# A decoder layer on one core: batches in one line of stages instead of a loop, value tiles turned in pairs by a transposing DMA

## The chip, the core and the metric

The program runs on one core of a Trainium2 chip. The profile names the engines of that core PE (TensorE: matrix products and, through them, transposes; PEld is its loading of weights), DVE (VectorE), ACT (ScalarE), POOL (GpSimd) and SP (SyncE, which here only issues DMA transfers). Each engine runs its own list of instructions in order and waits on semaphores for the others. The metric is the device time of one launch in microseconds, median of three runs. "Granted clock" is the TensorE clock that the throttle allowed, 1 being full speed.

## What is computed

Two batches of 1024 rows of 2048 numbers go through three residual steps, each behind a layer norm without weights:

```python
# xn = layernorm(x); 4 heads of 512; signs and scales from bv_q, bv_k, bv_v
scores = einsum('bthd,bshd->bhts', Q, K) * HD ** -0.5
attn   = where(causal, sigmoid(scores * 4.0), 0.0)          # no softmax
x = x + einsum('bhts,bshd->bthd', attn, V)                  # V = xn * v_bind
# crossing: both sides quantised to 0..255 with scale s and zero z
x = x + matmul(fake_quant(layernorm(x), s1, z1), fake_quant(ctx, s2, z2))
# FFN: h = layernorm(x); a router picks the top 8 of 512 slots,
# their values through two thin matrices, times a gate
u    = log1p(var(h)) / mean(log1p(var(h))) * 0.5 + sigmoid(gelu(h @ Wu1.T + bu1) @ Wu2.T) * 2.5
x    = x + gate(u) * (softmax(picked scores) @ aux_values[picked] @ Wvd.T @ Wvu.T)
```

`ctx` is 2048 x 2048 for each batch. The mean of the logarithm in `u` runs over all rows of both batches.

## The kernel before

**Tiles and stages.** A tile is 128 rows; a batch has eight (`NT`), the two have sixteen. Numbers in float32 are fed to PE as a high and a low float16 part, so each matrix product of the attention and the FFN is three products (high x high, high x low, low x high). First come the weights: DVE and ACT cut six blocks (four of `Wu1`, `Wq` and `Wvu`) into high and low parts that POOL's queue stores to DRAM, and PE multiplies the slot values with `Wvd` (the products `m1`). Then each engine runs a hardware loop over the two batches, `Fori(0, B)`, and behind it the FFN over sixteen tiles.

**One turn of the loop.** x is loaded, counted (`count`, L1017, the statistics of 512 columns), normalised. For each of four heads ACT normalises a tile's 512 columns into `xn` (L503), copies it to the value tile `V` as the high part, DVE subtracts it for the low part (L1039), PE turns `V` tile by tile into `QT` (`turn`, L704), DVE makes the keys `KT` from `QT` (`keys`: L1050 twice and L1051 once for each of four chunks). Then `scores` (L719), ACT's sigmoid and high part (L519, L523), DVE's low part and mask (L1058), `values` (L733), and `attended`: DVE multiplies by the value sign and scale (L1070) and adds to the residual. For the crossing, rows are quantised on ACT and DVE (`quant_x`), turned by PE (`turn_x`, L742) and summed by PE (`row_sums`, L753). `ctx` comes in four stripes of 512 columns, each in four pieces: loaded by SP, scaled by ACT (L528), rounded and clipped by DVE (L1084, L1087). `add_rows` adds the sixteen row blocks of a stripe to one (L1094 to L1097), `col_sums` (L760) sums that over the rows on PE, and `product` (L766) makes one tile of one stripe, 16 matmuls, which `crossed` (L1132, L1136) scales and adds to the residual. The rows go to DRAM and are read back for the FFN.

**What sets the order.** Nothing is scheduled: every engine's list is written out by hand, waits included. The loop ends with the order in which PE goes:

```python
                for t in range(NT + 2):
                    ...
                    if t >= 2:
                        product(0, t - 2)
                for s in range(1, NS):
                    col_sums(s)
                    for t in range(NT):
                        product(s, t)
```

and DVE's for stripes 1 to 3 has `if t == 5: add_rows(s + 1)` behind `crossed(s, t)`. In the FFN a tile is normalised on DVE (L1229), cut into parts by ACT (L598) and POOL (L444), turned by two transposing DMAs of SP's queue (L347, L349), projected by PE (L811 to L820), and finished on DVE, ACT and POOL (L446).

## Time and profile before

| | |
|---|---|
| three runs, us | 1219.11, 1227.5, 1239.72; median 1227.5 |
| profiled execution | 1222.46 us, of which its span is 1220.7 |
| PE busy | 987.0 us, 81% of the span |
| DVE, ACT, POOL busy | 919.7 (75%), 505.4 (41%), 179.8 (15%) us |
| mean granted clock of PE | 0.942 |
| DMA | 143.19 MB, mean 117 GB/s |

Busy is the time in which an engine worked on an instruction, over the whole span; an engine that is busy 81% of the time may still set the time alone in one stage and wait in another, which the stretches shown further down tell apart. The matmul ends are modelled, so a busy PE isn't necessarily at its peak rate. The rest of the run beside the span, 1.8 us, is what lies around the program.

### The profile page before, as it was taken

What the parts mean: (1) busy time and instruction counts of PE and PEld (TensorE: products, weight loads), DVE (VectorE), ACT (ScalarE), POOL (GpSimd) and SP (SyncE); (2) the same over time, 40 slices, a digit from 0 to 9 for tenths busy, and PEclk for the clock granted to TensorE, in tenths of its full rate; (3) what the DMA queues carried; (4) which work ended last, traced back from release to release, by engine and by line L of the source; (5) the groups of instructions that cost most, each with busy time, mean ns of one, the idle gap of its engine ahead of it and who ended that gap; (6) DMA issues with size and microseconds to landing.
All of it is one profiled execution on the core that took longest, in us unless ns stands there. A gap on an engine that the chain in (4) does not pass through costs nothing.

```text
span 1220.7 us, 17211 instructions
## 1 busy us (share of the span) xinstructions
PE 987.0 (81%) x5968; PEld 513.4 (42%) x5968; DVE 919.7 (75%) x1707; ACT 505.4 (41%) x657; POOL 179.8 (15%) x85
## 2 busy tenths in 40 slices
PE   1054999999689993189999986988729999999996
PEld 0052555454344341145555543433315554455452
DVE  5787778687988986768778798899765765766754
ACT  0315665647372200384755656322014433433422
POOL 0253000000000000000000000000055544535500
PEclk9996999999899997599999998999959999999998
DMA  9930000014114664000000330154774656557612
GB/s 321 389 165 1 1 1 1 1 56 172 49 70 144 223 233 161 1 1 1 2 1 1 138 139 36 70 191 163 301 207 105 168 159 190 137 178 202 140 70 104
DMA packets 114257, 143.19 MB, mean 117 GB/s; under 512 B 73838, under 2 KB 73841, under 8 KB 108278
## 3 DMA queue, kind: packets, MB, share of 16 engines
q1 hardware_dynamic: 97280, 106.44, 27.5%
q10 hardware_dynamic: 14102, 19.06, 4.5%
q0 software_dynamic: 2784, 16.53, 3.4%
q8 instruction: 51, 0.84, 0.3%
q14 instruction: 40, 0.33, 0.1%
HBM read 85.65 MB, written 39.59 MB: 103 GB/s over the span
## 4 chain that ended last, share of the span: by engine, by line
PE 40%; DVE 29%; DMA 10%; issue 9%; ACT 7%; ACTq 3%; DVEq 1%; SPq 0%; POOL 0%
PE bank L719 12%; PE bank L733 11%; DMA arena<-x_spill 7%; PE bank L766 7%; DVE arena L1017 3%; DVE arena L1084 3%; ACT arena L528 2%; DVE arena L1285 2%; DVE arena L1258 2%; PE bank L704 2%; ACTq L461 2%; DMA arena<-in_ctx_dram 2%; PE bank L862 2%; PE bank L815 2%; DVE arena L1132 1%
## 5 line engine op out<-in xcount | busy, mean ns | idle before, releaser
L766 PE MATMUL bank<-arena 128*128 128x512 bf16 x1024 | 230.3, 385 | 9.7 <-DVE arena L1132 9.7
L719 PE MATMUL bank<-arena 128*128 128x512 f16 (+3 forms) x1152 | 199.1, 328 | 7.3 <-DVE arena L1051 6.2
L733 PE MATMUL bank<-arena 128*128 128x512 f16 x864 | 197.0, 379 | 7.9 <-DVE arena L1070 7.9
L766 PEld LDWEIGHTS bank<-arena 128*128 128x128 bf16 x1024 | 99.3, 99 | 133.6 <-DVE arena L1132 15.3
L719 PEld LDWEIGHTS bank<-arena 128*128 128x128 f16 x1152 | 104.2, 98 | 99.2 <-DVE arena L1051 9.1
L1017 DVE BATCH_NORM_STATS2 arena<-arena 128x6 f32<-128x512 f32 x192 | 127.1, 688 | 8.7 <-issue 4.0
L733 PEld LDWEIGHTS bank<-arena 128*128 128x128 f16 x864 | 83.0, 98 | 104.9 <-DVE arena L1070 11.5
L426 POOL DMA_DIRECT2D arena<-wq_split x1 | 0.7, 737 | 746.8 <-PE bank L760 746.8
L528 ACT ACTIVATE arena<-arena 128x2048 f32<-128x2048 f32 x32 | 66.5, 2091 | 99.8 <-DVE arena L1017 63.2
L815 PE MATMUL bank<-arena 128*128 128x512 f16 x256 | 97.9, 383 | 0.0
L820 PE MATMUL bank<-arena 128*128 128x512 f16 x256 | 97.7, 382 | 0.0
L817 PE MATMUL bank<-arena 128*128 128x512 f16 x256 | 97.7, 382 | 0.0
L1058 DVE SCALAR_TENSOR_TENSOR arena<-arena 128x512 f16<-128x512 f32 (+3 forms) x96 | 53.4, 557 | 55.4 <-ACT arena L523 54.7
L704 PE MATMUL bank<-arena 128*128 128x128 f16 x512 | 35.5, 233 | 68.0 <-DVE arena L1039 66.5
L519 ACT ACTIVATE arena<-bank,arena 128x512 f32<-128x512 f32 (+3 forms) x96 | 54.9, 572 | 84.6 <-PE bank L719 84.5
L444 POOL TENSOR_TENSOR arena<-arena 128x2048 f16<-128x2048 f32 x16 | 65.3, 4082 | 135.8 <-ACT arena L598 124.3
L598 ACT ACTIVATE arena<-arena 128x2048 f16<-128x2048 f32 x16 | 30.6, 1911 | 105.2 <-DVE arena L1229 105.2
L446 POOL TENSOR_TENSOR arena<-arena 128x2048 f32<-128x2048 f32 x16 | 72.6, 4535 | 0.0
L1229 DVE TENSOR_SCALAR arena<-arena 128x2048 f32<-128x2048 f32 x16 | 21.5, 1346 | 63.4 <-DMA arena<-x_spill 63.3
L1132 DVE SCALAR_TENSOR_TENSOR arena<-bank,arena 128x512 f32<-128x512 f32 x64 | 47.8, 746 | 25.2 <-PE bank L766 22.5
L704 PEld LDWEIGHTS bank<-arena 128*128 128x128 f16 x512 | 33.4, 106 | 72.4 <-DVE arena L1039 67.2
L1039 DVE TENSOR_TENSOR arena<-arena 128x512 f16<-128x512 f32 x64 | 45.3, 724 | 19.4 <-ACT arena L503 18.9
(206 smaller groups left out, 1589.7 us busy)
## 6 DMA issues: line engine op xcount, KB each, us to landing
arena<-in_ctx_dram SPq DMA_DIRECT2D x32, 1024.0 KB, 5.0
arena<-x_spill SPq DMA_DIRECT2D x16, 1024.0 KB, 6.9
out_dram<-arena SPq DMA_DIRECT2D x16, 1024.0 KB, 4.8
arena<-in_x_dram SPq DMA_DIRECT2D x6, 2048.0 KB, 17.9
x_spill<-arena ACTq DMA_DIRECT2D x6, 2048.0 KB, 7.4
arena<-in_L_ffn_Wu_dram SPq DMA_DIRECT2D x4, 1024.0 KB, 9.8
arena<-in_x_dram SPq DMA_DIRECT2D x4, 1024.0 KB, 12.3
wu_split<-arena POOLq DMA_DIRECT2D x8, 512.0 KB, 8.3
```

Source lines behind the costliest of these rows:

```text
L444: pool.tensor_tensor(hp[:, n % 2, 1, :], hs[:, n % 2, :], hp[:, n % 2, 0, :], ALU.subtract)\
L446: pool.tensor_tensor(Y[:, n % NY, :], Y[:, n % NY, :], hs[:, n % 2, :], ALU.add).then_inc(yh_ready, 1)
L528: nc.scalar.activation(raw[:, j % 2], raw[:, j % 2], ACT.Identity, bias=Z2, scale=R2S)\
L704: last = nc.tensor.transpose(bank[c % 2][:, t * P:(t + 1) * P], V[:, h % 2, t, l, c * P:(c + 1) * P], ident16)
L719: last = nc.tensor.matmul(SB[k % 2][:, 0:n], KT[:, lk, c, s * P:(s + 1) * P], QT[:, lq, c, a:a + n], start=c == 0 and i == 0, stop=c == DC ...
L733: last = nc.tensor.matmul(PO[t % 2], A[:, la, a:a + P], V[:, h % 2, s, lv, :], start=s == 0 and i == 0, stop=s == t and i == 2)
L766: last = nc.tensor.matmul(SB[t % 2], q1T[:, t, k, :], Q2[:, s % 2, k, :], start=k == 0, stop=k == KC - 1)
L815: nc.tensor.matmul(banks[n % 2], hi, WT[:, 0, k, :], start=False, stop=False)
L817: nc.tensor.matmul(banks[n % 2], hi, WT[:, 1, k, :], start=False, stop=False)
L820: last = nc.tensor.matmul(banks[n % 2], lo, WT[:, 0, k, :], start=False, stop=k == KC - 1)
L1017: return nc.vector.bn_stats(bn[:, t, s, :], X[:, t, s * 512:(s + 1) * 512])
L1132: stt(xn[:, t % 2, :], SB[t % 2], cvec[:, t:t + 1], cb[:, s % 2, :], ALU.add, ALU.add)\
```

## The change

The loop over batches is gone. The program now goes through eight attentions (head `g` of both batches, `G = 8`), then 64 products (stripe `S = m // 8` of both batches, tile `t`), then the FFN, all unrolled. With that go these parts:

- **Start.** x of the first batch is loaded tile by tile, first on its queue. The cutting of the weight blocks and the `m1` products move from the front into the heads (`M1_AFTER`; the blocks into head 3).
- **Attention.** PE no longer turns `V`. `turn_v` on SP turns two tiles, both parts, by one transposing DMA into `QT`, whose layout is now tile, part, chunk, 128 columns; `KT` alike. PE's scores read 128 to 512 columns as so many pieces of 128 (the `rearrange` in the diff). Keys are a flip of signs alone, one DVE instruction for each chunk and each of three groups of tiles (`KEY_GROUPS`). The scales, `crow`, come in on POOL (`bind`, a multiply of the tile), which also adds the attended tile to the residual and issues its store (L617, L620).
- **Crossing.** Rows are turned by a transposing DMA (`turn_x`), summed by ACT (`row_sum`). The residual is not kept in the core: `load_xt` reads a piece of 128 x 512, ACT adds the row term (`add_c`), POOL the column term, DVE multiplies and adds in one instruction (`crossed`), `store_xt` writes it back. POOL makes the first, widest level of the tree (`add_half`), DVE the other three (`add_rows`). Six banks hold products instead of two. The second batch's rows are loaded, normalised and quantised during the first four stripes.
- **FFN.** The first two tiles are prepared while products 58 to 63 run (`turn(0)` at m = 60). From the third tile on the loop is the one before.

The core of the diff:

```diff
+KEY_GROUPS = [(0, 4), (4, 6), (6, 8)]
+NORM_AFTER = [[0, 1], [2, 3], [4], [5], [6], [7], [], []]
+HIGH_AFTER = [[], [0, 1], [2, 3], [4], [5], [6], [7], []]
...
+X_LOAD = {(4, 0): 0, (4, 3): 1, (4, 6): 2, (5, 0): 3, (5, 3): 4, (5, 6): 5, (6, 0): 6, (6, 3): 7, (6, 6): 8,
+          (7, 0): 9, (7, 2): 10, (7, 4): 11}
+X_SCALE = {(4, 2): 0, (4, 5): 1, (4, 7): 2, (5, 2): 3, (5, 5): 4, (5, 7): 5, (6, 2): 6, (6, 5): 7, (6, 7): 8,
+           (7, 1): 9, (7, 3): 10, (7, 5): 11}
...
+CTX_AT = {0: 0, 1: 1, 3: 2, 4: 3}
...
-            with sp.Fori(0, B) as b:
-                for i, (s, a, z) in enumerate(MOVES):
...
+            for t in range(NT):
+                sp.dma_start(X0[:, t, :], x_r[t]).then_inc(xt_loaded[t], 16)
+
+            def turn_v(g, t):
+                sp.wait_ge(v_ready, NT * g + t + 1)
+                if g > 0:
+                    sp.wait_ge(scores_ready, NPC * (g - 1) + PC_UNTIL[t])
+                sp.dma_start_transpose(QT[:, t - 1:t + 1].rearrange("p t l c n -> p (t l c) n"),
+                                       V[:, g % 2, t - 1:t + 1, :].rearrange("p t d -> p (t d)"))\
+                    .then_inc(qt_landed[t // 2], 16)
...
+            def turn_x(p):
+                sp.wait_ge(q1_ready, p + 1)
+                sp.dma_start_transpose(q1T[p // NT][:, p % NT], q1b[:, p % 2, :]).then_inc(q1t_landed[p % 2], 16)
...
+            for t in range(1, NT, 2):
+                turn_v(0, t)
+            for g in range(G):
+                for s in range(NT):
+                    at = (g, s)
...
+                    if g < G - 1 and s % 2 == 1:
+                        turn_v(g + 1, s)
...
+            for m in range(8):
+                load_xt(m)
+            load_ctx(4)
+            load_ctx(5)
+            for m in range(NM):
+                S, t = m // NT, m % NT
+                if m + 8 < NM:
+                    load_xt(m + 8)
+                if m >= 3:
+                    store_xt(m - 3)
+                if t in (2, 3) and S < B * NS - 1:
+                    load_ctx(4 * (S + 1) + t)
+                if t in (5, 6) and S < B * NS - 2:
+                    load_ctx(4 * (S + 2) + t - 5)
+                if m % 4 == 2 and m < 4 * NT:
+                    load_x1row(NT + m // 4)
+                if m % 4 == 2 and 6 <= m < 4 * NT + 4:
+                    turn_x(NT + m // 4 - 1)
...
+                if m == 60:
+                    turn(0)
...
+            def bind(g, t):
...
+                pool.tensor_tensor(xc[:, n % 2, :], xn[:, n % 2, :], crow[:, h * HD:(h + 1) * HD], ALU.mult)\
+                    .then_inc(xc_ready, 1)
...
+                pool.wait_ge(out_used, n + 1)
+                xs = resid(g, t)
+                pool.tensor_tensor(xs, xs, otmp[:, n % 2, :], ALU.add).then_inc(x1_ready, 1)
+                h = g % H
+                pool.wait_ge(x1_ready, n + 1)
+                pool.dma_start(x1_d[(g // H) * NT + t, :, h * HD:(h + 1) * HD], xs).then_inc(x1_stored[t], 16)
...
+            def add_half(S, q):
+                pool.wait_ge(q2_ready, 4 * S + 2 * q + 2)
+                if q == 0 and S >= 1:
+                    pool.wait_ge(cols_ready, S)
+                pool.tensor_tensor(tree[:, 4 * q:4 * q + 4, :], Q2[S % 2][:, 8 * q:8 * q + 4, :],
+                                   Q2[S % 2][:, 8 * q + 4:8 * q + 8, :], ALU.add).then_inc(half_ready, 1)
...
+            for m in range(NM):
+                S, t = m // NT, m % NT
+                pool.wait_ge(addc_ready, m + 1)
+                pool.wait_ge(cb_ready, S + 1)
+                pool.tensor_tensor(xt[m % 16], xt[m % 16], cb[:, S % 2, :], ALU.add).then_inc(addcb_ready, 1)
+                if t in (3, 6) and S < B * NS - 1:
...
+            def row_sum(p):
...
+                nc.scalar.activation(junk[p // NT], q1b[:, p % 2, :], ACT.Copy, accum_out=rsum[:, p:p + 1])\
+                    .then_inc(rowsum_ready, 1)
...
+            def add_c(m):
...
+                nc.scalar.activation(xt[m % 16], xt[m % 16], ACT.Identity, bias=cvec[:, b * NT + t:b * NT + t + 1])\
+                    .then_inc(addc_ready, 1)
...
+                            last = nc.tensor.matmul(SB[n % 3][:, 0:w].rearrange("p (t n) -> p t n", n=P),
+                                                    KT[:, s, lk, c, :], QT[:, t0:t1, lq, c, :],
+                                                    start=c == 0 and i == 0, stop=c == DC - 1 and i == 2)
...
-                def turn_x(t):
...
-                def row_sums(t):
...
+            for g in range(G):
+                scores(g, 0)
+                scores(g, 1)
+                for s in range(2, NT + 2):
+                    if s < NT:
+                        scores(g, s)
+                    values(g, s - 2)
+                    if (g, s - 2) in M1_AFTER:
+                        slot_values(M1_AFTER[g, s - 2])
+
+            def col_sums(S):
+                pe.wait_ge(tree_ready, S + 1)
...
+                if s == 0:
+                    pe.wait_ge(q1t_landed[t % 2], 16 * ((NT * b + t) // 2 + 1))
+                if t == 0:
+                    pe.wait_ge(q2_ready, 4 * S + 4)
+                if m < 3:
+                    pe.wait_ge(sig_ready, NPC * G)
+                elif m < 6:
+                    pe.wait_ge(out_used, NT * G)
+                else:
+                    pe.wait_ge(mm_used, m - 5)
+                for k in range(KC):
...
+            col_sums(0)
+            for m in range(NM):
+                product(m)
+                if m % NT == NT - 1 and m < NM - 1:
+                    col_sums(m // NT + 1)
...
+            def keys(g, i):
+                t0, t1 = KEY_GROUPS[i]
+                for t in range(t0, t1, 2):
+                    dve.wait_ge(qt_landed[t // 2], 16 * (g + 1))
                 for c in range(DC):
...
+                    last = ts(KT[:, t0:t1, :, c, :], QT[:, t0:t1, :, c, :],
+                              sgnqk[:, (g % H) * DC + c:(g % H) * DC + c + 1], None, ALU.mult)
+                last.then_inc(kt_ready, 1)
...
+                tt(otmp[:, n % 2, :], PO[n % 3], vbrow[:, h * HD:(h + 1) * HD], ALU.mult).then_inc(out_used, 1)
...
+            def add_rows(S):
+                dve.wait_ge(half_ready, 2 * S + 2)
+                link(tt(tree[:, 0:4, :], tree[:, 0:4, :], tree[:, 4:8, :], ALU.add))
+                link(tt(tree[:, 0:2, :], tree[:, 0:2, :], tree[:, 2:4, :], ALU.add))
+                tt(tree[:, 0, :], tree[:, 0, :], tree[:, 1, :], ALU.add).then_inc(tree_ready, 1)
...
+            def crossed(m):
+                dve.wait_ge(mm_ready, m + 1)
+                dve.wait_ge(addcb_ready, m + 1)
+                stt(xt[m % 16], MM[m % 6], S12, xt[m % 16], ALU.mult, ALU.add).then_inc(mm_used, 1)
+
+            def count_x2(m):
+                S, t = m // NT, m % NT
+                dve.wait_ge(mm_used, m + 1)
+                nc.vector.bn_stats(bnC[:, t, S % NS, :], xt[m % 16]).then_inc(x2_counted, 1)
...
+            for m in range(NM):
+                S, t = m // NT, m % NT
+                crossed(m)
+                if m >= 1:
+                    count_x2(m - 1)
+                if m == 1:
+                    second_norm(1)
+                if t in CTX_AT and S < B * NS - 1:
+                    quant_ctx(4 * (S + 1) + CTX_AT[t])
+                if m % 4 == 1 and 5 <= m < 4 * NT + 4:
+                    quant_x(NT + m // 4 - 1)
...
+                if t == 7 and S < B * NS - 1:
+                    add_rows(S + 1)
+                if m == 32:
+                    third_norm(0)
```

**First place, the change of a head.** On PE before, between the last values of a head and its successor: L704 are the transposes of `V`, L733 the values; an ISA row is a register or a wait.

```order
L699 ISA
L704 MATMUL bank<-arena 128x128 [waits v_ready]
L704 MATMUL bank<-arena 128x128 x31
L725 ISA
L729 ISA [waits attn_ready]
L733 MATMUL bank<-arena 128x512 [waits out_used]
L733 MATMUL bank<-arena 128x512 x20
L701 ISA
L704 MATMUL bank<-arena 128x128 [waits qlo_ready]
L704 MATMUL bank<-arena 128x128 x15
```

And PE now (L991 are values, L978 scores):

```order
L991 MATMUL bank<-arena 128x512 [waits out_used,attn_ready]
L991 MATMUL bank<-arena 128x512 x20
L991 MATMUL bank<-arena 128x512 [waits out_used,attn_ready]
L991 MATMUL bank<-arena 128x512 x23
L978 MATMUL bank<-arena 128x512 [waits kt_ready,sig_ready]
L978 MATMUL bank<-arena 128x512 x11
L978 MATMUL bank<-arena 128x512 [waits kt_ready,sig_ready]
L978 MATMUL bank<-arena 128x512 x11
```

The transposes are gone from between the values; the first scores of the next head follow the last values and wait for keys (`kt_ready`).

**Second place, the end of a stripe in the crossing.** PE before, with the column sum L760 and products L766:

```order
L766 MATMUL bank<-arena 128x512 x15
L758 ISA
L759 ISA [waits q2_ready]
L760 MATMUL bank<-arena 128x512 [waits cb_ready]
L764 ISA
L766 MATMUL bank<-arena 128x512 [waits mm_used]
L766 MATMUL bank<-arena 128x512 x15
```

PE now, with the column sum L1018 and products L1034:

```order
L1034 MATMUL bank<-arena 128x512 [waits mm_used]
L1034 MATMUL bank<-arena 128x512 x15
L1018 MATMUL bank<-arena 128x512 [waits cb_ready,tree_ready]
L1034 MATMUL bank<-arena 128x512 [waits mm_used,q2_ready]
L1034 MATMUL bank<-arena 128x512 x15
L1034 MATMUL bank<-arena 128x512 [waits mm_used]
```

The place among the products is the same, the wait is for another semaphore, `tree_ready`. On DVE before, the tree (L1094 to L1097) and the product behind it (L1132), with the waits between:

```order
L88 ISA
L1093 ISA [waits dve_order]
L1094 TENSOR_TENSOR arena<-arena 128x4096 [waits cols_ready]
L88 ISA
L1095 TENSOR_TENSOR arena<-arena 128x2048 [waits dve_order]
L88 ISA
L1096 TENSOR_TENSOR arena<-arena 128x1024 [waits dve_order]
L88 ISA
L1097 TENSOR_TENSOR arena<-arena 128x512 [waits dve_order]
L1130 ISA
L1131 ISA [waits mm_ready]
L1132 SCALAR_TENSOR_TENSOR arena<-bank,arena 128x512 [waits x2_ready]
```

DVE now, the last two products of a stripe (L1434, and L1439 their statistics), the tree (L1344 to L1346), and the first product of the next stripe:

```order
L1434 SCALAR_TENSOR_TENSOR arena<-bank,arena 128x512 [waits addcb_ready,mm_ready]
L1439 BN_STATS arena<-arena 128x6 [waits mm_used]
L1344 TENSOR_TENSOR arena<-arena 128x2048 [waits half_ready]
L1345 TENSOR_TENSOR arena<-arena 128x1024 [waits dve_order]
L1346 TENSOR_TENSOR arena<-arena 128x512 [waits dve_order]
L1340 TENSOR_SCALAR arena<-arena 128x1 [waits rowsum_ready]
L1434 SCALAR_TENSOR_TENSOR arena<-bank,arena 128x512 [waits addcb_ready,mm_ready]
L1439 BN_STATS arena<-arena 128x6 [waits mm_used]
L1334 TENSOR_SCALAR arena<-arena 128x2048 [waits mm_ready,ctx_scaled]
```

Before, this tree stands behind the sixth product of a stripe (the eighth in the first stripe), with the products left after it; now it stands behind the eighth in all of them.

**Third place, POOL beside the attentions.** Before, POOL's list goes from the scales of the values (L413 to L417, on small tables) straight to the loads of the FFN weights:

```order
L414 TENSOR_SCALAR arena<-arena 128x512
L415 TENSOR_TENSOR arena<-arena 128x512
L416 TENSOR_TENSOR arena<-arena 128x512
L417 TENSOR_SCALAR arena<-arena 128x512
L426 DMA arena<-wq_split 128x2048
L427 DMA arena<-score_rhs 65x1024
L428 DMA arena<-wu_split 128x16384
L429 DMA arena<-wvu_split 128x4096
```

Now, in the later part of a head, with `bind` L607, the residual add L617 and its store L620:

```order
L607 TENSOR_TENSOR arena<-arena 128x512 [waits v_ready,vhi_ready,xn_ready] x6
L617 TENSOR_TENSOR arena<-arena 128x512 [waits out_used]
L620 DMA x_spill<-arena 128x512 [waits x1_ready]
L607 TENSOR_TENSOR arena<-arena 128x512 [waits v_ready,vhi_ready,xn_ready]
L617 TENSOR_TENSOR arena<-arena 128x512 [waits out_used]
L620 DMA x_spill<-arena 128x512 [waits x1_ready]
L607 TENSOR_TENSOR arena<-arena 128x512 [waits v_ready,vhi_ready,xn_ready]
L617 TENSOR_TENSOR arena<-arena 128x512 [waits out_used]
L620 DMA x_spill<-arena 128x512 [waits x1_ready]
```

Two instructions of 128 x 512 for each tile and head stand where there were none.

## Rows read from the trace of the kernel before

**Rows 1.** Windows by stage; length, PE, PEld, DVE, ACT, POOL busy, clock, DMA, GB/s.

```profile
0.00:111.00 111.00, 27.17 (x195) 23.13 (x196) 82.54 (x158) 25.25 (x25) 38.78 (x46) 0.91 0.66 241
...
469.00:521.50 52.50, 5.59 (x62) 5.16 (x63) 40.74 (x111) 12.29 (x15) 0.00 (x0) 0.54 0.12 41
...
907.40:1220.70 313.30, 296.34 (x1760) 152.21 (x1760) 201.72 (x421) 118.55 (x190) 128.51 (x30) 0.97 0.53 144
```

**Rows 2.** Windows of one middle head and of eight tiles beside POOL.

```profile
167.10:217.80 50.70, 50.52 (x317) 27.02 (x316) 38.93 (x73) 30.46 (x48) 0.00 (x0) 1.00 0.00 1
...
90.50:104.60 14.10, 0.09 (x2) 0.09 (x3) 13.17 (x16) 6.06 (x8) 12.18 (x8) 0.50 0.00 1
```

**Rows 3.** Timeline of PE one head earlier; start, length, line, shape, count, idle before.

```profile
153.79 1.95 PE L704 MATMUL bank<-arena 128*128 128x128 f16 x32
...
155.58 4.70 PE L733 MATMUL bank<-arena 128*128 128x512 f16 x21
```

**Rows 4.** TensorE's timeline at the stage changes.

```profile
17.59 1.91 PE L674 MATMUL bank<-arena 64*48 64x512 f32 x2 [17.59 <-DMA arena<-in_L_ffn_bu_dram]
...
67.39 16.76 PE L689 MATMUL bank<-arena 128*128 128x128 f32 x128 [11.83 <-DMA arena<-in_L_ffn_aux_values_dram]
...
331.05 1.89 PE L742 MATMUL bank<-arena 128*128 128x128 bf16 x16 [6.02 <-DVE arena L1112]
...
333.58 4.27 PE L766 MATMUL bank<-arena 128*128 128x512 bf16 x16
...
441.02 27.80 PE L766 MATMUL bank<-arena 128*128 128x512 bf16 x128 [0.20 <-DVE arena L1132]
...
898.26 0.58 PE L868 MATMUL bank<-arena 128*128 128x1 f32 x2 [20.77 <-DVE arena L1290]
```

**Rows 5.** Lines by form, whole span; columns: count, busy us, mean ns, idle before.

```profile
L1017 DVE BATCH_NORM_STATS2 arena<-arena 128x6 f32<-128x512 f32 x192 | 127.1, 688 | 8.7 <-issue 4.0 <-DVE arena L1005 0.3
...
L1132 DVE SCALAR_TENSOR_TENSOR arena<-bank,arena 128x512 f32<-128x512 f32 x64 | 47.8, 746 | 25.2 <-PE bank L766 22.5 <-DVE arena L1125 1.8 <-DVE arena L1116 0.9
...
L1051 DVE SCALAR_TENSOR_TENSOR arena<-arena 128x1024 f16<-128x1024 f16 x32 | 41.1, 1284 | 1.1
...
L1084 DVE TENSOR_SCALAR arena<-arena 128x2048 bf16<-128x2048 f32 x32 | 38.9, 1216 | 15.1 <-ACT arena L528 15.1
...
L444 POOL TENSOR_TENSOR arena<-arena 128x2048 f16<-128x2048 f32 x16 | 65.3, 4082 | 135.8 <-ACT arena L598 124.3 <-issue 11.5
...
L1050 DVE TENSOR_SCALAR arena<-arena 128x1024 f16<-128x1024 f16 x32 | 15.4, 482 | 3.1 <-ACT arena L508 3.1
...
L1095 DVE TENSOR_TENSOR arena<-arena 128x2048 f16<-128x2048 f16 x8 | 9.8, 1225 | 0.3
```

**Rows 6.** Lines by form from 90.5 to 104.6 us, POOL busy.

```profile
L1039 DVE TENSOR_TENSOR arena<-arena 128x512 f16<-128x512 f32 x8 | 8.0, 998 | 0.3
...
L1150 DVE CAST arena<-arena 128x512 f16<-128x512 f32 x8 | 5.7, 717 | 2.3 <-ACT arena L498 2.3
...
L415 POOL TENSOR_TENSOR arena<-arena 128x512 f32<-128x512 f32 x2 | 2.9, 1428 | 0.2
```

**Rows 7.** Lines by form from 498 to 515 us, POOL idle.

```profile
L1039 DVE TENSOR_TENSOR arena<-arena 128x512 f16<-128x512 f32 x8 | 5.5, 692 | 0.3
...
L1150 DVE CAST arena<-arena 128x512 f16<-128x512 f32 x8 | 3.4, 420 | 2.3 <-ACT arena L498 2.3
```

**Rows 8.** The DMA view, 907.4 to 1200 us, then 20 to 60 us.

```profile
q1 hardware_dynamic: 65411, 42.81, 54.5%
...
out_dram<-arena SPq DMA_DIRECT2D x14, 1024.0 KB, 4.8
...
arena<-x_spill SPq DMA_DIRECT2D x12, 1024.0 KB, 6.9
...
arena<-arena SPq DMA_TRANSPOSE x29, 4.3
...
DMA packets 10085, 15.10 MB, mean 377 GB/s; under 512 B 4655, under 2 KB 4655, under 8 KB 9828
```

1694 lines of the change are left out of this document (900 added, 794 removed).

## Prediction

> **What bounds the kernel now.** I read the busy times by stage first, then TensorE's own timeline inside each stage, then who it waits for. In a middle head TensorE is busy 50.52 of 50.7 us at the full clock, VectorE 38.9, ScalarE 30.5, POOL not at all [rows 2]: within a head TensorE is the bound. The FFN is the same kind of stage, 296 of 313.3 us busy [rows 1]. What TensorE loses lies between stages: 111 us before the first scores, of which it worked 27; 52.5 us between the batches, of which it worked 5.6 [rows 1]; and more than 20.8 us before the FFN [rows 4]. The last product of a batch is followed at once by nothing, because layer norm, store, reload and the first transposes of the next stage stand in a row behind it. So the change is to be costed as: which of these gaps go, what work leaves TensorE, and which stages then stop being bound by TensorE. The sum is made against the profiled span of 1220.7 us, run 1222.5; the median of the runs shown, 1227.5, is 0.4% above that.
>
> **The start.** The split of the FFN weights leaves the front of the program, and x is loaded first. What stays in the chain: small tables (in the old program TensorE's first matmul waited 17.6 us for such loads behind bulk traffic [rows 4]; two tiny matmuls and copies follow, so about 21), then 32 statistics of 0.69 us [rows 5] to 43, the norm's small links to about 49, eight tiles passed from ScalarE to POOL to ScalarE to VectorE. POOL's multiply at 1.43 and VectorE's subtract at 0.69 [rows 6, 7] shut each other out, so 2.1 us a tile, 17 us, to 66; one transposing DMA of 4.3 us [rows 8] and the last keys: **70 us** where 111 was. If tables land at 10 it is 60, if POOL's path is a third slower it is 78.
>
> **Attention, eight heads in a row.** TensorE loses its 64 transposes a head: 32 of them advance the timeline by 155.58 - 153.79 = 1.79 us [rows 3], so 3.6 a head and 50.7 becomes 47.2, or 377.6 for eight. The products of slot values, 16.8 us in the old preface [rows 4], now sit in heads 2 and 3: 394 us. VectorE: the key work of four times (2 x 0.48 + 1.28) = 9.0 us becomes four tensor_scalars 1024 wide at 0.48 [rows 5] and eight 512 wide. Those have no row; between 0.24 and 0.48, I take 0.3: 4.3 us together. Eight adds of 0.69 [rows 7] go to POOL. 38.9 - 9.0 + 4.3 - 5.5 = 28.7 us a head. New on POOL: 16 instructions of 1.43 us, 22.9 us a head, where POOL had none.
>
> Here lies the price. When POOL was busy 86% of a stretch, VectorE's subtract took 0.998 us instead of 0.692 and its cast 0.717 instead of 0.420 [rows 6, 7]: eight of each lost 4.8 us beside some 12.2 us of POOL work [rows 2], 39%. So 39% of 22.9, 8.9 us, comes onto VectorE's 28.7 in each head: 37.6, below 47.2. The Trainium skill, "SBUF — State Buffer", section "Who interferes with whom", says that VectorE with two inputs in SBUF (or in a two-port mode) and POOL lock each other out, the later one for the whole of the other's instruction. By that rule alone up to all of POOL's 22.9 us would come onto VectorE in each head; the trace agrees that the two stretch each other, at 39%.
>
> Extra work by head: heads 0 to 2 count the second batch, 32 x 0.69 / 3 = 7.3, so 45, hidden under TensorE. Head 3 cuts six weight blocks in two halves of 1.28, 15.4 us, with some 4 of small links: 57 against TensorE's 47.2 + 8.4 = 55.6. Head 4 quantises three rows, 1.22 us for the first pass [rows 5] and some 0.7 for the second over half the bytes, 1.91 together, and has a norm of about 6: 49. Waits in a fixed order between four engines add a little: I take 405 for 394. The queue of SP carries the transposes past row loads that wait for counts; the last pair of a head is due only after values 5, 6 and 7, 63 x 0.21 = 13 us behind its tiles, and needs about 2 to issue, 4.3 to land and 1.2 for the keys, so it stays hidden. If that cover is gone, each head change shows up to 10 us.
>
> **The crossings, 64 products in a row.** TensorE's transposes and row sums of the quantised rows go to DMA and ScalarE. Eight products are 27.80 us [rows 4], 64 are 222. But the column sum of the next stripe of eight is now issued behind the eighth product, and the tree it needs is added on VectorE behind that product's own result (the second place shown with the change). TensorE therefore stops at each of seven stripe ends: 0.75 for the result, 0.69 for the statistic [rows 5], 1.23 [rows 5] and about 0.7 and 0.4 for the three adds, each half as wide as the one before, 0.3 of signals, about 4.1 us, plus 0.4 for the sum itself. Then the clock: after 6.0 us of idleness 16 transposes took 1.89 where 32 take 1.95 [rows 3, 4], and the next product 4.27 instead of 3.48, a loss of 1.7; for a 4 us stop I take 1.4. Seven times 5.9 is 41 us, new in this program.
>
> In the first four stripes two other demands are as large. DMA: eight loads and eight stores of 256 KB, four pieces of ctx and two rows of 1 MB are 10.5 MB, at 377 GB/s [rows 8] 27.8 us; two transposes on top. In the FFN the SP queue was busy 54.5% of 292.6 us, 159 us, for 14 stores and 12 loads of 1 MB, 72 us at that rate, and 29 transposes [rows 8], so 3.0 us each: 33.8 us a stripe. VectorE: 8 x (0.75 + 0.69) + 6 x 1.91 + 2.3 = 25.3, plus 39% of POOL's 8 x 1.43 + 2 x 4.1 = 19.6 [rows 5, 6]: 33. TensorE with its stop: 33.7. Three equal demands that wait for each other don't fit into the largest; I add 3 us for each of four stripes and 3 for two norms: 222 + 41 + 15 = **278**. Without any of the additions it would be 251; at two thirds of the DMA rate 334.
>
> **Into the FFN.** The first two tiles are normalised and turned while products 58 to 63 run, 17 us, and the weights come earlier, so the 29 us before the FFN go. What stays is the mean over both batches: norm of the second batch, logarithm, sum, about 13 us with POOL's 4.1 us instructions in the way, of which the first quarter of a projection hides 4. Bounds are 0 and the 20.8 of [rows 4]; I take 9. The FFN itself is unchanged at 313.3, less 2 for a start at full clock: 320.
>
> Sum: 70 + 405 + 278 + 320 = 1073 us of span, 1075 with the 1.8 outside, **1079** at the median's 0.4%.
>
> **Rivals.** (1) POOL blocks VectorE for all of its time, not 39% of it. Attention becomes VectorE's: 28.7 + 22.9 + extras is 59 in heads 0, 1 and 2, 71 in head 3, 63 in head 4, some 56 in heads 5 and 6, 46 in head 7, in all about 470, 65 more, and the crossing grows by 0.61 x 19.6 = 12 us in four stripes and 7 in three: 69. 1079 + 134 = 1213, within 2%. Against it stands that VectorE lost only 39% where it had hardly anything but such two-input work, and that 11 us a head are statistics and products read from PSUM. Half of it gives 1146. The section of the Trainium skill named above would come out at the full price if POOL always came first. (2) DMA: at two thirds of its rate a stripe of the first four is 48 us, 11 more, and the reload of the FFN weights adds some 12 to the later ones, 56 more: 1135. The trace has 377 GB/s only where bulk loads run alone. (3) Everything hides: 64 + 394 + 251 + 314 and the same additions: about 1030. (4) Slower than before: the moving operand of the scores is now read in pieces of 128 columns set apart, instead of 512 in a row. Nothing in the trace shows such a matmul. If TensorE took them at half speed, the scores' 23 us a head would double, 184 us in all: 1263. It decides from a mean of about 0.41 us for a 512-wide one upward, against the 0.21 now. (5) The transposing DMA in pairs does not hide (the cover above is gone): 7 x 10 us, 1149.
>
> **How the numbers follow.** Forecast, 1045 to 1115: 0.55. Rival 3: 0.17. Rival 1 by halves, rivals 2 and 5, 1115 to 1203: 0.21. Rival 1 in full: 0.04. Rival 4: 0.03. Likeliest is 1079; 1030 to 1150 leaves out half of rival 3, the upper part of the halves and the last two, about 0.2. Two per cent of the median, 25 us, is about what a measurement tells from no change (three runs spread over 21): faster 0.93, same 0.04, slower 0.03.
>
> **What would show it.** First scores near 66 to 70 us. A head in 47 to 48 us with TensorE busy throughout, and heads 3 and 4 longer, with VectorE two-input instructions stretched where POOL works. Seven stops of 4 to 6 us in the crossing, each before the column sum and released by VectorE's third tree add; ctx pieces late in the first four stripes if DMA binds. No stop before the first projection, one of about 9 us behind its first quarter. I am wrong if scores matmuls take more than 0.25 us each, if POOL's multiply stays in flight when VectorE starts two-input work more than half the time, or if stripes five to seven take much more than 34 us.

## The result: no gain

The changed kernel takes 1232.39 us, median of 20 runs (1224.61 to 1238.14), beside 1229.82 before: a ratio of 1.0045, with a 95% interval from 1.0024 to 1.0066. (Ratios here are taken from the undisturbed runs alone, so they differ a little from the quotient of the medians.) The forecast was 1079 in a range of 1030 to 1150. So the 150 us that were expected are not there, and the question is which stages have kept them.

The profiled span is 1230.2 us. By stage, from the first scores, the first column sum and the first projection, against the forecast's sum:

| stage | forecast, us | measured, us | difference |
|---|---|---|---|
| start | 70 | 59.3 | -11 |
| attention, eight heads | 405 | 488.5 | +83 |
| crossings | 278 | 349.2 | +71 |
| FFN | 320 | 333.2 | +13 |

The windows of the changed kernel, in the columns of [rows 1]: the start; heads 1, 4 and 6 (counted from 0); the third, fifth and sixth stretch between column sums; the FFN.

```profile
0.00:59.30 59.30, 17.41 (x39) 7.01 (x40) 40.90 (x127) 16.52 (x25) 32.24 (x50) 1.00 0.54 178
...
110.30:160.80 50.50, 47.17 (x253) 23.50 (x252) 40.01 (x75) 27.96 (x46) 24.86 (x24) 1.00 0.81 238
...
290.10:371.00 80.90, 52.32 (x254) 24.68 (x253) 49.69 (x101) 35.48 (x49) 26.28 (x26) 0.85 0.74 180
...
432.50:493.90 61.40, 50.68 (x253) 24.06 (x252) 41.99 (x72) 33.27 (x49) 26.14 (x25) 0.94 0.82 203
...
638.30:686.30 48.00, 30.09 (x128) 13.21 (x130) 32.89 (x34) 21.61 (x19) 20.89 (x10) 0.82 0.78 241
...
734.50:798.40 63.90, 29.88 (x127) 12.88 (x129) 30.78 (x60) 17.62 (x16) 24.58 (x18) 0.74 0.81 272
798.40:832.50 34.10, 29.99 (x127) 13.16 (x130) 21.38 (x27) 13.74 (x13) 19.44 (x10) 0.93 0.70 249
...
897.00:1230.20 333.20, 299.72 (x1763) 152.43 (x1762) 207.39 (x452) 118.87 (x191) 128.83 (x31) 0.96 0.53 146
```

Head 1 takes 50.5 us with PE busy 47.2: the work is as forecast, but the head is as long as one before in [rows 2], where PE was busy throughout. Head 4 takes 80.9 and head 6 61.4, and there no engine is busy for more than 83% of the time: DVE has 42 of 61.4 us, ACT 33, POOL 26, the DMA engines 0.82. The same holds for the stripes: 48 us, of which PE works 30 and DVE 33. So no engine's own work sets these stages. The mean granted clock (third column from the end) shows the stops too: 0.82 in a stripe with a long one, 0.93 in one with a short one.

PE's timeline names the waits (start, length, line, shape, count, in brackets the idle time before and who ended it): two stops of a middle head, then the ends of the third, fifth and seventh stripe and the sum for the logarithm's mean in the FFN's start (L1121).

```profile
482.91 11.20 PE L991 MATMUL bank<-arena 128*128 128x512 f16 x45 [5.66 <-DVE arena L1286]
...
498.74 12.88 PE L978 MATMUL bank<-arena 128*128 128x512 f16 x60 [2.04 <-DVE arena L1263]
...
686.25 0.61 PE L1018 MATMUL bank<-arena 128*128 128x512 f16 x1 [17.81 <-DVE arena L1346]
...
798.43 0.61 PE L1018 MATMUL bank<-arena 128*128 128x512 f16 x1 [32.39 <-DVE arena L1346]
...
866.83 0.61 PE L1018 MATMUL bank<-arena 128*128 128x512 f16 x1 [4.66 <-DVE arena L1346]
...
909.49 0.59 PE L1121 MATMUL bank<-arena 128*128 128x1 f32 x2 [9.08 <-DVE arena L1532]
```

L991 are values, waiting for a bank that DVE's `attended` (L1286) frees; L978 are scores, waiting for keys (L1263); L1018 is the column sum, waiting for the tree (L1346). The seven stops at stripe ends are 14.9, 17.5, 17.8, 18.1, 32.4, 3.8 and 4.7 us, where 4.1 each were forecast: 109 against 29. The last two are what the forecast described; the first five have something else in them. The stop in the FFN's start is 9.1, forecast 9.

What stands behind the 17.8 us shows in the third stretch. DVE:

```profile
652.28 4.43 DVE L1326 TENSOR_SCALAR arena<-arena 128x2048 bf16<-128x2048 bf16 x1
...
672.53 1.23 DVE L1334 TENSOR_SCALAR arena<-arena 128x2048 bf16<-128x2048 f32 x1 [6.80 <-ACT arena L797]
...
675.66 4.04 DVE L1325 TENSOR_SCALAR arena<-arena 128x2048 bf16<-128x2048 f32 x1
...
683.80 1.20 DVE L1344 TENSOR_TENSOR arena<-arena 128x2048 f16<-128x2048 f16 x1
...
685.77 0.42 DVE L1346 TENSOR_TENSOR arena<-arena 128x512 f16<-128x512 f16 x1
```

ACT, then POOL, then SP's queue in the same stretch:

```profile
670.40 2.09 ACT L797 ACTIVATE arena<-arena 128x2048 f32<-128x2048 f32 x1 [8.45 <-DMA arena<-in_ctx_dram]
```

```profile
651.19 4.97 POOL L626 TENSOR_TENSOR arena<-arena 128x2048 f16<-128x2048 bf16 x1 [5.00 <-DVE arena L1336]
...
674.56 4.06 POOL L626 TENSOR_TENSOR arena<-arena 128x2048 f16<-128x2048 bf16 x1 [10.84 <-DVE arena L1336]
```

```profile
647.29 0.38 SPq L436 DMA_DIRECT2D arena<-in_ctx_dram  x1
656.74 0.32 SPq L420 DMA_DIRECT2D arena<-x_spill  x1
657.11 5.03 SPq L424 DMA_TRANSPOSE arena<-arena  x1
...
663.29 0.42 SPq L436 DMA_DIRECT2D arena<-in_ctx_dram  x1
```

Read it from the end. The tree (L1344 to L1346) follows the quantised row L1325, which takes 4.04 us beside POOL's add (L626) and 1.22 without; that follows the fourth piece of ctx (L1334), which waited 6.8 us for ACT (L797), which waited 8.45 for the load. SP issued that load at 663.29, 16 us after the third (647.29): between them stand the load of a row (L420), which waits for the row before it to be quantised, and its transposing DMA (L424), which holds the queue for 5.03 us. Part of that wait, 3.7 us, comes from the row's second pass, L1326: it took 4.43 us, from 652.28 to 656.71, where it takes 0.69 alone, and POOL's add ran from 651.19 to 656.16.

That last pair is the full block that the prediction cites from the Trainium skill, "SBUF — State Buffer", section "Who interferes with whom", there for a VectorE instruction in a two-port mode: whoever comes first keeps the shared ports for its whole instruction. The trace agrees here, at 3.7 us on an instruction of 0.7, which ended 0.55 us after POOL's; the mode itself isn't in the trace. The 39% of the prediction came from [rows 6], beside POOL instructions of 1.4 us; the run that cuts POOL's add, below, measures the price again.

In head 6, ACT waits for DVE's quantised row before it can sum it (L791), while scores that are ready for their sigmoid (L734) wait for ACT. PE had finished a piece of them at 467.45, and ACT took it up at 480.41. PE, then ACT:

```profile
465.98 1.47 PE L978 MATMUL bank<-arena 128*128 128x256 f16 x12
```

```profile
478.50 1.91 ACT L791 ACTIVATE arena<-arena 128x2048 bf16<-128x2048 bf16 x1 [6.32 <-DVE arena L1326]
...
480.41 0.45 ACT L734 ACTIVATE arena<-bank,arena 128x256 f32<-128x256 f32 x1
```

In head 4, POOL's maximum over the partitions (L649) is shown with 0.38 us, but POOL does nothing else for 8.2 us before and 7.3 us after it, with no wait that the profile shows, and the next head's tiles (L607) wait behind, then ACT:

```profile
318.18 0.38 POOL L649 PARTITION_ALL_REDUCE arena<-arena  x1 [8.17 <-issue]
325.81 2.48 POOL L607 TENSOR_TENSOR arena<-arena 128x512 f32<-128x512 f32 x2 [7.25 <-issue]
```

```profile
327.09 0.63 ACT L725 ACTIVATE arena<-arena 128x512 f16<-128x512 f32 x1 [11.32 <-POOL arena L607]
```

### The profile page after: what moved, and what is told of

Its sections match the earlier page's. It is cut to its first block, busy times and chain, and to the rows that moved or that the text cites. A ratio compares the mean times of both kernels' runs of the same rounds, so it can differ in the third digit from the quotient of the medians.

```text
span 1230.2 us, 14116 instructions
## 1 busy us (share of the span) xinstructions
PE 965.2 (78%) x4955; PEld 469.7 (38%) x4976; DVE 820.2 (67%) x1509; ACT 507.0 (41%) x698; POOL 533.4 (43%) x357
## 4 chain that ended last, share of the span: by engine, by line
DVE 33%; PE 22%; issue 15%; DMA 14%; POOL 7%; ACT 7%; SPq 1%; ACTq 0%; POOLq 0%; DVEq 0%
DMA arena<-x_spill 8%; PE bank L1034 6%; PE bank L978 6%; POOL arena L662 3%; DMA arena<-arena 3%; DVE arena L1502 2%; POOL arena L626 2%; DVE arena L1263 2%; DVE arena L1529 2%; DVE arena L1256 2%; DVE arena L1326 2%; DVE arena L1272 2%; DMA wu_split<-arena 2%; PE bank L1111 2%; PE bank L991 2%
## 5 line engine op out<-in xcount | busy, mean ns | idle before, releaser
L978 PE MATMUL bank<-arena 128*128 128x512 f16 (+3 forms) x1152 | 206.2, 336 | 59.5 <-DVE arena L1263 41.7
L1034 PE MATMUL bank<-arena 128*128 128x512 bf16 x1003 | 234.2, 394 | 2.8 <-DMA arena<-arena 1.6
L991 PE MATMUL bank<-arena 128*128 128x512 f16 x864 | 203.2, 389 | 38.4 <-DVE arena L1286 38.4
L978 PEld LDWEIGHTS bank<-arena 128*128 128x128 f16 x1152 | 107.1, 100 | 156.0 <-issue 55.7
L1034 PEld LDWEIGHTS bank<-arena 128*128 128x128 bf16 x1024 | 103.6, 101 | 131.9 <-issue 18.5
L617 POOL TENSOR_TENSOR arena<-arena 128x512 f32<-128x512 f32 x64 | 83.9, 1310 | 142.1 <-DVE arena L1286 142.0
L607 POOL TENSOR_TENSOR arena<-arena 128x512 f32<-128x512 f32 x64 | 86.1, 1355 | 126.8 <-ACT arena L716 107.2
L991 PEld LDWEIGHTS bank<-arena 128*128 128x128 f16 x864 | 84.6, 100 | 145.6 <-DVE arena L1277 39.0
L662 POOL TENSOR_TENSOR arena<-arena 128x512 f32<-128x512 f32 x64 | 91.3, 1448 | 67.8 <-ACT arena L848 44.1
L626 POOL TENSOR_TENSOR arena<-arena 128x2048 f16<-128x2048 bf16 x16 | 68.6, 4288 | 108.5 <-DVE arena L1336 108.4
L1272 DVE SCALAR_TENSOR_TENSOR arena<-arena 128x512 f16<-128x512 f32 (+3 forms) x96 | 70.8, 740 | 64.5 <-ACT arena L738 64.4
L797 ACT ACTIVATE arena<-arena 128x2048 f32<-128x2048 f32 x32 | 66.7, 2086 | 89.9 <-DMA arena<-in_ctx_dram 89.9
L1062 PE MATMUL bank<-arena 128*128 128x512 f16 x256 | 98.9, 386 | 0.0
L1064 PE MATMUL bank<-arena 128*128 128x512 f16 x256 | 98.6, 385 | 0.0
L1067 PE MATMUL bank<-arena 128*128 128x512 f16 x256 | 98.4, 385 | 0.0
L734 ACT ACTIVATE arena<-bank,arena 128x512 f32<-128x512 f32 (+3 forms) x96 | 54.5, 568 | 105.6 <-PE bank L978 98.3
L1018 PE MATMUL bank<-arena 128*128 128x512 f16 x8 | 4.4, 554 | 111.7 <-DVE arena L1346 111.7
L1434 DVE SCALAR_TENSOR_TENSOR arena<-bank,arena 128x512 f32<-128x512 f32 x64 | 47.5, 742 | 66.7 <-PE bank L1034 56.8
L1334 DVE TENSOR_SCALAR arena<-arena 128x2048 bf16<-128x2048 f32 x32 | 48.1, 1502 | 59.0 <-ACT arena L797 59.0
L1256 DVE TENSOR_TENSOR arena<-arena 128x512 f16<-128x512 f32 x64 | 64.9, 1030 | 22.4 <-ACT arena L725 21.6
```

What stands on the lines that cost most here:

```text
L607: pool.tensor_tensor(xc[:, n % 2, :], xn[:, n % 2, :], crow[:, h * HD:(h + 1) * HD], ALU.mult)\
L617: pool.tensor_tensor(xs, xs, otmp[:, n % 2, :], ALU.add).then_inc(x1_ready, 1)
L626: pool.tensor_tensor(tree[:, 4 * q:4 * q + 4, :], Q2[S % 2][:, 8 * q:8 * q + 4, :], Q2[S % 2][:, 8 * q + 4:8 * q + 8, :], ALU.add).then_in ...
L662: pool.tensor_tensor(xt[m % 16], xt[m % 16], cb[:, S % 2, :], ALU.add).then_inc(addcb_ready, 1)
L978: last = nc.tensor.matmul(SB[n % 3][:, 0:w].rearrange("p (t n) -> p t n", n=P), KT[:, s, lk, c, :], QT[:, t0:t1, lq, c, :], start=c == 0 a ...
L991: last = nc.tensor.matmul(PO[n % 3], A[:, la, a:a + P], V[:, g % 2, s, lv * HD:(lv + 1) * HD], start=s == 0 and i == 0, stop=s == t and i ...
```

## The experiments

All are edits of the changed kernel (1232.4 us); ratios are to the kernel before on the same chip, whose medians lie between 1229.8 and 1231.0. Line numbers shift by a few from kernel to kernel.

**The sum of a row later on ACT.** In heads 4 to 7:

```diff
                         if p < NT:
                             scale_x(p)
-                            row_sum(p)
+                            held.append(p)
```

`held` is emptied behind the scores of the next block, and ctx pieces are scaled a block later.

> Edit, in heads 4 to 7 only: ScalarE sums a quantised row one score block later than it scales it, instead of right behind it, and the four pieces of ctx are scaled one block later. The same work, another order. Theory W (the heads lost their time to waits that stand in a hand-written order: ScalarE waits for VectorE's quantised row while finished scores wait for ScalarE): heads 5 and 6 fall from 61.5 to 53 to 55 us, head 4 from 81 to about 76, head 7 from 54 to about 51, in all 20 to 30 us less than the changed kernel, a total of about 1205. Rival L (POOL's instructions shut VectorE out) and rival D (the DMA engines are short): the same instructions and bytes, so heads 5 and 6 stay within 2 us and the total within 5.

Measured: 1237.5, ratio 1.0035 (1.0000 to 1.0069). Heads 5 and 6 (from one long group of values to the next, 61.7 and 61.4 us in the changed kernel) became 66.0 and 64.8. So this form of the theory falls, and both heads lie outside the rivals' 2 us as well: ACT's wait only moved by a block, the next row's load was issued later still, and keys waited 5.2 us for a value transpose.

**POOL's maximum left out**: `partition_all_reduce` becomes `tensor_copy`.

> Leaves out the maximum over the partitions: POOL's two reductions over all partitions, at the start of heads 3 and 4, become copies of 3 and 1 numbers a partition. Theory P (the reduction holds POOL for some 8 us before and 7 after the span that the trace shows, and the binding of the next head's tiles waits behind it, then ScalarE, then the scores): head 3 falls by about 6 us (from 71) and head 4 by about 10 (from 81), total about 16 less, 1216. Rival: it lies beside other waits (the weight blocks in head 3, the row sums in head 4), and both heads together change by under 4 us.

Measured: 1214.1, ratio 0.9815 (0.9736 to 0.9894), near the first expectation; the first column sum comes 17 us earlier, 530.9 instead of 547.8. The hold is real.

**The ctx piece first on SP.**

```diff
-                if t in (2, 3) and S < B * NS - 1:
-                    load_ctx(4 * (S + 1) + t)
+                if t == 2 and S < B * NS - 1:
+                    load_ctx(4 * (S + 1) + 2)
+                    load_ctx(4 * (S + 1) + 3)
```

> Edit, in the crossing only: the load of the fourth piece of the next stripe of ctx is issued right behind the third, ahead of the row load and the transposing DMA that stand between them in SP's queue. Theory W (SP's queue holds the load back behind a row that isn't quantised yet and a transpose that takes 5 us to issue; the load lands some 7 us before it is scaled): the load is issued some 10 to 13 us earlier, the stops at the ends of the first four stripes fall from 15 to 18 us to 7 to 10, the fifth by a few us, in all 30 to 40 us less, 1195 to 1200. Rival D (the DMA engines are the limit, the load only moves what waits): the stops fall by under 3 us each, total by under 10. Rival L (POOL's first level of the tree is what ends last): under 3 us each as well.

Measured: 1192.5, ratio 0.9628 (0.9550 to 0.9706), a little below what theory W gave. The stops are 13.2, 10.8, 10.8, 10.8, 13.2, 8.5, 3.8: 71 us instead of 109; the first four fell less than expected (7 to 10) and the fifth more. No byte was saved, so the DMA engines were not what ended last here. The fifth stop, 32.4, held the reload of the FFN weights on POOL's queue, which delayed the same piece (the ctx loads of that time took 22.5 us to land, median of three); now the piece is ahead of it.

What is left is a circle. DVE in one stripe of this kernel, at the stripe's first product and at its end:

```profile
639.17 0.75 DVE L1435 SCALAR_TENSOR_TENSOR arena<-bank,arena 128x512 f32<-128x512 f32 x1 [6.12 <-PE bank L1035]
...
673.60 0.42 DVE L1347 TENSOR_TENSOR arena<-arena 128x512 f16<-128x512 f16 x1
```

From 639.17 to 674.02 DVE has one gap, of 2.2 us. A stripe of 41.1 us is the column sum, 6.1 us to the first product's result, DVE's list of 34.9, and the column sum again.

**The tree's first level on DVE.** POOL's two `add_half` of a stripe move to DVE, behind the second and the fourth ctx piece.

> Edit, in the crossing only: the first level of the tree, two adds of 2048 columns a stripe, goes from POOL (4.1 us each and more) to VectorE (some 1.2 each), from the second stripe on. Rival L (while POOL adds, VectorE's rounding and clipping take 4.4, 4.0 and 1.6 us where they take 0.7, 1.2 and 0.7 elsewhere): the stops at the ends of the first four stripes fall by 5 to 8 us each, 20 to 30 in all, a total of about 1205. Theory W alone (the late piece of ctx ends last, the tree is only behind it): 2 to 3 us each, about 10 in all, 1220. Rival D: no change.

Measured: 1212.1, ratio 0.9809 (0.9730 to 0.9887). The first four stops are 11.9, 13.0, 13.6 and 12.4: 3 to 6 us less each, between the two expectations.

**Both together.**

> Two edits of the crossing together: the fourth piece of ctx loaded first, and the first level of the tree on VectorE. With the load first, a stripe was 41.1 us, of which VectorE worked 35 without a break from the first product's result to the tree; 8.7 of these 35 were rounding and clipping stretched beside POOL's two adds, and the adds would be 2.5. Theory C (a stripe is a circle: column sum, first product, VectorE's whole list, tree, column sum): 41.1 - 8.7 + 2.5 = 35 us a stripe, four times 6 less than with the load first, about 1168. If the two edits only remove the same wait: about 1190.

Measured: 1177.8, ratio 0.9545 (0.9476 to 0.9614); the second to fourth stretch are 36.1, 38.1 and 37.1 us. Closer to the circle (35) than to "the same wait" (41); the time lies midway between the two (1168 and 1190). DVE's lines of one stripe, grouped (count, busy, mean ns), first with the ctx piece first only:

```profile
L1327 DVE TENSOR_SCALAR arena<-arena 128x2048 bf16<-128x2048 bf16 x2 | 6.1, 3033 | 0.1
...
L1326 DVE TENSOR_SCALAR arena<-arena 128x2048 bf16<-128x2048 f32 x2 | 5.3, 2631 | 0.0
...
L1337 DVE TENSOR_SCALAR arena<-arena 128x2048 bf16<-128x2048 bf16 x4 | 3.7, 934 | 0.1
```

and with both edits:

```profile
L1325 DVE TENSOR_SCALAR arena<-arena 128x2048 bf16<-128x2048 bf16 x2 | 1.4, 694 | 0.1
...
L1324 DVE TENSOR_SCALAR arena<-arena 128x2048 bf16<-128x2048 f32 x2 | 2.4, 1214 | 0.0
...
L1335 DVE TENSOR_SCALAR arena<-arena 128x2048 bf16<-128x2048 bf16 x4 | 5.6, 1407 | 0.1
```

The row's passes fall from 3033 and 2631 ns to 694 and 1214. The clip of ctx rises from 934 to 1407: another POOL add, of the column term, now stands beside it.

**The column sum later, behind the fourth product.**

```diff
                 product(m)
-                if m % NT == NT - 1 and m < NM - 1:
-                    col_sums(m // NT + 1)
+                if m % NT == 3 and m >= NT:
+                    col_sums(m // NT)
```

> One edit: the column sum of a stripe stands behind its fourth product instead of ahead of its first, so that the tree may come 14 us later without a stop. If the stop is only the late tree: 10 to 14 us less at each of the first five stripe ends, 4 at the last two, total about 1165 to 1175. If the stripes go round in a circle (late ctx, late tree, late column term, late crossed tiles, late banks), part of it comes back as stops elsewhere: stripes of 42 us or more, total 1190 to 1210.

Measured: 1245.8, ratio 1.0127 (1.0082 to 1.0172): slower, outside both expectations. PE now stops ahead of the stripe's first product, for the clipped ctx:

```profile
625.41 15.56 PE L1034 MATMUL bank<-arena 128*128 128x512 bf16 x63 [20.13 <-DVE arena L1336]
```

DVE may cross a tile only with the column term, and the ctx pieces of the next stripe stand behind crossed tiles in its list. Whoever asks for the sum later delays the whole list.

**All four in the crossing.** With the sum behind the fourth product, the ctx piece first, the tree on DVE, and the weights' reload at product 52.

> Four edits, all in the crossing: the fourth piece of ctx loaded ahead of the row and its transpose, the first level of the tree on VectorE, the column sum of a stripe behind its fourth product instead of ahead of the first, and the reload of the FFN weights issued at product 52 instead of 36. If the stops are made of separate late links that add up: the seven stops (109 us) all but vanish, stripes of 30 to 36 us, crossing from 349 to 255 to 270, total 1140 to 1150. If the first four stripes are bound by a resource (VectorE some 30 us a stripe, the DMA engines 80% busy), they stay at 38 to 40 us: crossing about 285 to 295, total about 1170.

Measured: 1207.4, ratio 0.9825 (0.9775 to 0.9875), outside both expectations; the first three stretches between the first products of a stripe are 40 to 43 us, and each ends with a stop of PE of 12 us, for the clipped ctx. So it is worse than two of its four parts together (1177.8). The late sum, which alone made the program slower, is the likely reason; the fourth part, the later reload, was not run by itself.

**The tree early instead.** As ctx_and_tree, with `add_rows` behind the fifth product and the weights at product 52.

> As the run before, and the tree is added right behind the first level, after the fifth product of a stripe instead of behind the eighth; the reload of the FFN weights goes from product 52 instead of 36. Theory C: the circle opens, TensorE asks for the column sum when the tree has long been there, and a stripe of the first four is VectorE's own work, some 31 to 33 us, the others 28 to 30 with no stop; crossing 349 to about 250, total about 1130 to 1140. If the stop only moves to the first product of a stripe (its ctx pieces, as when the sum was asked behind the fourth product): above 1160.

Measured: 1164.7, ratio 0.9454 (0.9396 to 0.9513): the time of the second expectation, but not its mechanism. The stop stays ahead of the column sum, at some 6 us in the first stripes:

```profile
616.65 0.61 PE L1017 MATMUL bank<-arena 128*128 128x512 f16 x1 [5.61 <-DVE arena L1352]
...
653.76 0.61 PE L1017 MATMUL bank<-arena 128*128 128x512 f16 x1 [6.24 <-DVE arena L1352]
```

When PE has finished the eighth product of a stripe (647.5), DVE is at the fifth, behind which the tree now stands. DVE's list of some 31 us and three waits of 2 us each for ACT and POOL are what this stripe of 37 is made of.

**Value transposes cut to a quarter** in heads 1 to 7 (512 of 2048 columns are turned).

> Leaves out three quarters of what the transposing DMAs of the value tiles carry in heads 1 to 7 (each turns 512 of its 2048 columns; the keys and scores of these heads then use old data in the rest); issues, waits and all other work stay. Rival D for the heads (the DMA engines are the limit: 51 of 61.5 us busy in heads 5 and 6, more than a head of 47 us holds): heads 5 and 6 fall from 61.5 to 55 or less, heads 3 and 4 by some 5 each, total 25 to 35 less, about 1200. Theory W (waits in a fixed order; DMA busy but not what ends last): heads 5 and 6 stay above 60, total less by under 8.

Measured: 1220.9, ratio 0.9919 (0.9887 to 0.9952). Heads 5 and 6: 62.4 and 62.1, as before the edit. The 10 us come from heads 2 to 4.

**POOL's residual add cut** to 16 of 512 columns.

> Leaves out the residual add of the attention on POOL for all but 16 of 512 columns; its waits and the store stay. Rival L for the heads (POOL shuts VectorE out): some 10 us less of POOL's work a head gives VectorE 3 to 4 us back, heads 1 to 6 fall by 3 to 5 us each, total 20 to 30 less, about 1205. Theories W and D: VectorE has some 19 us to spare in heads 5 and 6, so under 1.5 us a head, total less by under 10.

Measured: 1210.9, ratio 0.9871 (0.9805 to 0.9936). The first column sum comes 22 us earlier, 2.7 a head: just under the low end of what POOL's lock was expected to give. Heads 5 and 6: 58.3 and 59.3. No instruction of DVE was changed, and yet DVE's busy time fell with POOL's. The pages of the changed kernel and of this run (busy us, share, count):

```profile
PE 965.2 (78%) x4955; PEld 469.7 (38%) x4976; DVE 820.2 (67%) x1509; ACT 507.0 (41%) x698; POOL 533.4 (43%) x357
```

```profile
PE 963.1 (80%) x4955; PEld 471.2 (39%) x4976; DVE 777.1 (64%) x1509; ACT 506.8 (42%) x698; POOL 469.9 (39%) x357
```

DVE is busy 43 us less for 63.5 us less of POOL, about two thirds, where the prediction took 39%.

**The rows spread over a head.** Scaled behind blocks 1, 3 and 5 instead of 3, 6 and 8 (the dictionary `X_SCALE`), the next load as soon as a row is quantised.

> Edit, in heads 4 to 7 only: the eight rows of the first batch are scaled, quantised and turned behind the first, third and fifth block of scores of a head instead of the third, sixth and eighth; the next row is loaded as soon as one is quantised (the sum's unused output goes to another place), the sum one block later, and ctx later by a block. The same instructions. Theory W for the heads (a row is a chain load, scale, quantise, sum through three queues, placed where VectorE has no slack, ahead of the late value tiles; moving the sum alone left the load in the way): heads 5 and 6 fall from 61.4 to 53 to 56, head 4 by some 5, total 15 to 25 less, about 1212. If the rows cost what they cost wherever they stand: heads 5 and 6 stay above 60.

Measured: 1229.5, ratio 0.9961 (0.9920 to 1.0003). Heads 5 and 6: 60.6 and 66.5. The stop ahead of the late values fell from 5.7 to 2.3 and 3.4 us, but a new one took its place: at the start of head 6 PE waited 6.5 us for keys, 2.0 in the changed kernel. DVE's keys at the end of head 5, and SP's queue at that time:

```profile
429.31 1.14 DVE L1266 TENSOR_SCALAR arena<-arena 128x512 f16<-128x512 f16 x4 [6.95 <-DMA arena<-arena]
...
436.57 1.14 DVE L1266 TENSOR_SCALAR arena<-arena 128x512 f16<-128x512 f16 x4 [4.92 <-DMA arena<-arena]
```

```profile
413.18 8.15 SPq L424 DMA_TRANSPOSE arena<-arena  x1
...
422.54 4.74 SPq L351 DMA_TRANSPOSE arena<-arena  x1
...
429.42 4.92 SPq L351 DMA_TRANSPOSE arena<-arena  x1
```

The keys wait 7.0 and 4.9 us for value transposes (L351), which stand behind a row's transpose (L424) that held the queue for 8.15 us.

**Both at once**: rows spread and the value transposes cut to a quarter.

> As rows_spread, and leaves out three quarters of what the value transposes carry in heads 1 to 7. Alone, neither edit shortened heads 5 and 6. If two limits lie one behind the other (the rows in the lists of ScalarE and VectorE, the transposes in SP's queue), taking both away gives heads 5 and 6 of 52 to 56 us, total about 1200. If something else holds these heads (POOL, VectorE's own work): they stay at 60 or more.

Measured: 1192.0, ratio 0.9690 (0.9657 to 0.9724). PE's long group of values in heads 4, 5 and 6:

```profile
344.50 9.87 PE L997 MATMUL bank<-arena 128*128 128x512 f16 x45 [2.11 <-DVE arena L1292]
...
396.43 9.87 PE L997 MATMUL bank<-arena 128*128 128x512 f16 x45 [1.16 <-DVE arena L1292]
...
447.80 9.87 PE L997 MATMUL bank<-arena 128*128 128x512 f16 x45 [1.25 <-DVE arena L1292]
```

Heads 5 and 6 are 51.9 and 51.4 us. Neither edit alone shortened them by a microsecond on average; together they give 10 each. Two limits lay one behind the other.

**The row's transpose last in SP's queue**, all transposes whole:

```diff
-                    if at in X_SCALE and X_SCALE[at] < NT:
-                        turn_x(X_SCALE[at])
+                    if at in X_TURN:
+                        turn_x(X_TURN[at])
```

`X_TURN` puts the third row of a head behind block 8.

> As rows_spread, and the transposing DMA of the row that is quantised behind the fifth block goes behind the last value transpose of the head. With the rows spread, the long stop before the late value tiles halved, but the keys of the next head waited 5 to 7 us for value transposes that stood in SP's queue behind a row's transpose (5 to 8 us each). Theory Q (the order in SP's queue): heads 5 and 6 fall from 64.5 to 53 to 57 us, total about 1205 to 1212. Theory D (seven transposes and 9 MB are more than the DMA engines do in a head, in whatever order): heads 5 and 6 stay at 59 or more, total 1220 or more.

Measured: 1219.7, ratio 0.9888 (0.9852 to 0.9924), some 9 us below the rows spread alone, at the edge of "the DMA engines are short". Heads 5 and 6: 57.3 and 62.5, between the two theories. So order on the queue is part of the second limit. The DMA engines were busy 0.94 and 0.92 of these two heads, beside 0.83 in the changed kernel, so some of the rest may be their own time; how much isn't settled by these runs.

**The maximum over the partitions on PE.** Two tiny products and one reduction on DVE in place of POOL's instruction.

> Edit, at the start of heads 3 and 4: the maximum over the partitions is made by turning 3 (1) columns on TensorE, one reduction on VectorE and one small product that spreads the result, instead of POOL's reduction over all partitions. The same result. If POOL's 15 us hold was the cost: total 12 to 17 less, 1215 to 1220. If TensorE's two waits for VectorE cost as much: within 5 of the changed kernel.

Measured: 1219.3, ratio 0.9907 (0.9869 to 0.9946), as expected: 13 of the 18 us that leaving it out gave.

**What paid, together.**

> The edits that paid, together: ctx piece first, first level of the tree on VectorE, tree early, weights later, and the maximum over the partitions on TensorE. They lie in different stages, so their gains add: 1165 - 14, about 1150. If the heads' gain is taken back by the crossing's first stripe: 1160 or more.

Measured: 1157.0, ratio 0.9415 (0.9380 to 0.9451), between the two expectations: 8 us below the crossing's edits alone, where the maximum alone gave 13.

> As the run before, with the rows spread and their transposes behind the values' as well, and ScalarE's sum of a row in the crossing one product later. Theory Q: some 20 us less than all_but_rows, about 1130. Theory D: the same as all_but_rows within 6 us, about 1150.

Measured: 1140.6, ratio 0.9257 (0.9213 to 0.9302), 16.5 us below the run before: between the two expectations. This version is faster than both kernels. Its attention and its crossing, in the columns of [rows 1]:

```profile
58.70:521.20 462.50, 410.35 (x2153) 208.22 (x2153) 338.93 (x649) 231.73 (x355) 202.52 (x183) 0.97 0.81 214
521.20:803.00 281.80, 239.48 (x1033) 104.51 (x1033) 229.36 (x304) 138.23 (x127) 106.95 (x79) 0.90 0.92 291
```

Attention 462.5 instead of 488.5, crossing 281.8 instead of 349.2, while PE, DVE and ACT are busy for nearly the same time over the whole span (968.5, 815.7 and 505.4 us, beside 965.2, 820.2 and 507.0); POOL is busy 470.2 instead of 533.4.

## Why the prediction was wrong

**Start.** Right in kind, 11 us too long, by small amounts everywhere: the statistics began at 18 instead of 21 and took 19.1 instead of 22 us, and the norm, the tiles and the keys behind them were together some 5 us shorter.

**Attention.** Heads 0 and 1 (51.0 and 50.5, forecast 47.2) were nearly right. DVE's total was too (40.0 us in head 1, forecast 45), but that is in part luck: the price of POOL's work was two thirds and not 39%, so DVE's own work was probably less than the sum had. PE worked 410.9 us in the eight heads, 17 more than the 394 of the sum, at a mean granted clock of 0.95; the other 78 us are waits, where 11 were taken. What failed is the sentence "Waits in a fixed order between four engines add a little: I take 405 for 394". Three things were priced as busy time on one engine and cost waits on four. First, the rows of the crossing: 1.91 us of DVE each in the sum; in truth a chain of load, scale, quantise, sum and transpose through SP, ACT and DVE, which held ACT 6.3 us in head 6 while finished scores waited. Spreading the rows and leaving out three quarters of the transposes gave 10 us a head back in heads 5 and 6; either alone gave none. Second, "some 4 of small links" and "a norm of about 6" in heads 3 and 4 had POOL's maximum in them, worth 13 to 18 us; I had no row for it and set it to nothing. Third, POOL's residual add, 2.7 us a head against PE, though DVE had idle time: its cost falls on the chain, not on the sum. The three don't explain all 83 us: the best version still needs 462.5, and its heads 3 to 6 take 69, 60, 61 and 56 us, where PE's work in the sum was 55.6 for head 3 and 47.2 for the others. One more chain is seen at the end of head 3, and no run takes it away: ACT's cut of a weight block (L773) waits for the store of an earlier one, DVE's low part (L1310) for ACT, and PE for the keys behind it, where the sum had 15.4 us of DVE and no wait. ACT, DVE and PE:

```profile
290.12 2.00 ACT L773 ACTIVATE arena<-arena 128x2048 f16<-128x2048 f32 x1 [8.22 <-DMA wu_split<-arena]
```

```profile
292.16 2.48 DVE L1310 SCALAR_TENSOR_TENSOR arena<-arena 128x1024 f16<-128x1024 f32 x2 [6.84 <-ACT arena L773]
```

```profile
300.56 13.23 PE L978 MATMUL bank<-arena 128*128 128x512 f16 x60 [7.67 <-DVE arena L1263]
```

**Crossing.** Each ingredient was there: DVE 33 us a stripe (measured 32.9), PE 33.7 with its stop, the stop of 4.1 (3.8 and 4.7 where nothing else was late). The failed step is "I add 3 us for each of four stripes" for three equal demands. They don't run beside each other with a little friction. The tree at the end of DVE's list feeds the column sum that starts PE's next stripe, and the first result feeds DVE's list: PE's first product (6 us) and DVE's whole list (35) stand in series, 41 us even with the ctx piece early, and 48 with it behind a row's transpose. With another order, and the tree's first level on DVE instead of POOL, the crossing took 281.8, where the forecast was 278; that the two are so close is chance, since it took several edits, and stops of 6 us and one of 13 were left. The price of the lock was the other error: 39% of POOL's time, where the row's second pass paid 3.7 us beside one add of 5, and two thirds came out with POOL's add of the heads cut.

**FFN.** The stop of 9 was right to 0.1, a choice between 0 and 20.8 and so in part luck. The rest is 324 instead of 311; PE's waits for the finishing product's banks rose from 5.0 to 11.6 us there; the cause stays open.

**The rivals.** POOL's lock in full (1213 forecast) gave a time near the measured one for a wrong reason: its price was higher than 39%, but DVE was never the bound in the heads, at 42 of 61 us. The DMA rival (1135) gave 48 us for the first stripes, and the third is 48.0, but not for its reason: the same bytes in another order on SP's queue took 41.1. Right in it was the reload of the FFN weights, which stands in the fifth stretch of 63.9 us. In heads 5 and 6 lighter transposes alone changed nothing; as a second limit behind the rows the rival holds, to a part that is open. Scores in pieces of 128 columns: twelve matmuls of 512 take 2.75 us before and after, so that rival had no substance. The paired transposes weren't always hidden: ahead of head 3 DVE's keys waited 11.2 us for one, but PE lost only 1.5 by it, far from the rival's 10 at each head change; when rows stood elsewhere the keys lost 5 to 7 us.

## What to carry to other kernels

When work is moved into another stage's gaps, cost it as a chain: list for each step the queue it stands in, what waits behind it there, and who waits for that; a short step that waits can be dearer than a long one that doesn't. When two or three engines are forecast with equal demands in a stage, draw who feeds whom: if the last of one list starts the next round of the other, add up the steps once round (here 6 us to the first product and DVE's list of 35) instead of taking the largest demand. And an experiment that takes away one of two limits may show nothing; take both away before a cause is dropped.

## What was not expected of the hardware

A transposing DMA held the issuing queue for 1.7 to 12.2 us in the changed kernel (L351 and L424), where half of the plain transfers held it for at most 0.43 us. POOL's maximum over 128 partitions of one number each, shown with 0.38 us, held POOL for some 16 us (from the end of L607 at 310.0 to the next at 325.8), and without the two maxima of the program it was 18 us shorter. A pass over 2048 bf16 columns on DVE took 0.69 us alone and 4.43 us beside one POOL add. Over the whole program, 63.5 us less of POOL's work made DVE 43 us less busy, with the same instructions.
